# Graph layer: 5 and 4 gathered tiles by turns on TensorE, scatter over two column halves

### Which function is being tuned?

```python
h = relu(layernorm(x))                       # 6250 x 64
msg = relu(h[src] + edge_attr)               # 206250 x 64: the gather
agg = segment_sum(msg, dst, num_segments=6250)   # the scatter
out = x + relu((h + agg) @ W1 + b1) @ W2 + b2
```

### Which lines change?

In the repeated turns TensorE takes 5, 4, 5, 4 tiles of the four chunks in place of 4 each, and GpSimd 8, 9, 8, 9; turn 0 has one tile more on TensorE, the last three turns are as before. In the scatter the even tiles of a chunk go to columns 0 to 63 of the array and PSUM partitions 0 to 63, the odd ones to columns 64 to 127 and partitions 64 to 127. `agg` and `w1` get 128 partitions; the odd half of `agg` starts at zero, and the first layer, contracting over 128 rows, adds the halves. Three buffers of the start share memory with others, and the load of the indices now waits for the sum of the slot's old chunk, where it waited for its gathers.

```diff
-PE_TILES = (4, 4, 4, 4)
-PE_FIRST = (3, 4, 4, 4)
+PE_TILES = (5, 4, 5, 4)
+PE_FIRST = (3, 4, 5, 4)
 PE_LAST = ((4, 4, 4, 4), (3, 4, 3, 4), (3, 3, 2, 2))
...
-        agg = sb("agg", [D, AGG_COLS])
-        w1_sb = sb("w1_sb", [D, D])
+        agg = sb("agg", [2 * D, AGG_COLS])
+        w1_sb = sb("w1_sb", [2 * D, D])
...
             for r in range(TILES_PER_CHUNK):
-                hot, cols = hots(r, r in (0, TILES_PER_CHUNK - 1))
-                last = nc.tensor.matmul(bank[0:D, cols], msg[u][:, r, :], hot, start=(r == 0),
-                                        stop=(r == TILES_PER_CHUNK - 1))
+                ends = r < 2 or r >= TILES_PER_CHUNK - 2
+                half = slice(r % 2 * D, r % 2 * D + D)
+                hot, cols = hots(r, ends)
+                last = nc.tensor.matmul(bank[half, cols], msg[u][:, r, :], hot, start=(r < 2),
+                                        stop=(r >= TILES_PER_CHUNK - 2))
             last.then_inc(signal, 1)
...
-                for u in range(h * PAIR, end):
-                    sp.wait_ge(gathered[u], 16 * pool_through(t - 1, u) if isinstance(t, int) else
-                               t * (16 * pool_tiles(1, u)) + 16 * (pool_tiles(0, u) - pool_tiles(1, u)))
+                sp.wait_ge(summed, t * SLOTS + (end - SLOTS))
                 sp.dma_start(idx_pair[h][:, :, :], src_t[:, rows, :]).then_inc(idx_loaded[h], 16)
-
-                sp.wait_ge(summed, t * SLOTS + (end - SLOTS))
                 sp.dma_start(edge_pair[h][:, :, :, :], edges_t[:, rows, :, :]).then_inc(edge_loaded[h], 16)
...
             pool.wait_ge(iota_made, 4)
+            nc.gpsimd.memset(agg[D:2 * D, :], 0.0).then_inc(odd_half_zeroed, 1)
+            pool.wait_ge(odd_half_zeroed, 1)
...
                 nc.vector.tensor_tensor(agg[:, bass.ds(base, WIN)], agg[:, bass.ds(base, WIN)],
-                                        ps[u % 2][0:D, 0:WIN], ALU.add).then_inc(accumulated, 1)
+                                        ps[u % 2][:, 0:WIN], ALU.add).then_inc(accumulated, 1)
```

More of the change, by code:

```diff
@@ L212, in build @@
         base_f = sb("base_f", [P, N_CHUNKS])
-        rel_0 = sb("rel_0", [P, N_CHUNKS, TILES_PER_CHUNK], I32)
         rel = sb("rel", [P, N_CHUNKS, TILES_PER_CHUNK], I32)
@@ L229, in build @@
         onehot = [sb(f"onehot{u}", [P, TILES_PER_CHUNK, WIN]) for u in range(SLOTS)]
-        src_k = sb("src_k", [P, P * PE_MAX], I32)
         key_h = sb("key_h", [P, P * PE_MAX], F16)
-        src_c = sb("src_c", [P, N_CHUNKS, PE_MAX], I32)
         cand_mask = sb("cand_mask", [P, N_CHUNKS * PE_MAX, CAND])
@@ L242, in build @@
         keyhot = [sb(f"keyhot{i}", [P, KEY_BLOCKS, P * PE_MAX], F16) for i in range(2)]
+        src_k = msg[2].rearrange("p r d -> p (r d)")[:, 0:P * PE_MAX].bitcast(I32)
+        src_c = msg[1].rearrange("p r d -> p (r d)")[:, 0:N_CHUNKS * PE_MAX].bitcast(I32).rearrange(
+            "p (c r) -> p c r", r=PE_MAX)
+        rel_0 = keyhot[1][:, :, :].rearrange("p a e -> p (a e)")[:, 0:2 * N_CHUNKS * TILES_PER_CHUNK].bitcast(I32) \
+            .rearrange("p (c r) -> p c r", r=TILES_PER_CHUNK)
         quot_k = [keyhot[0][:, 2 * i:2 * i + 2, :].rearrange("p a e -> p (a e)").bitcast(F32) for i in range(2)]
@@ L280, in build @@
         zeros_made = sem("zeros_made")
+        odd_half_zeroed = sem("odd_half_zeroed")
         place_step = sem("place_step")
@@ L461, in _ @@
             sp.dma_start(b1_sb[:, :], b1).then_inc(weights_loaded, 16)
-            sp.dma_start(w1_sb[:, :], w1).then_inc(weights_loaded, 16)
+            for half in range(2):
+                sp.dma_start(w1_sb[half * D:(half + 1) * D, :], w1).then_inc(weights_loaded, 16)
             sp.dma_start(w2_sb[0:D, :], w2).then_inc(weights_loaded, 16)
@@ L622, in _ @@
                                  ACT.Copy, scale=0.0, bias=1.0).then_inc(ones_made, 1)
-            act.wait_ge(weights_loaded, 16 * 5)
+            act.wait_ge(weights_loaded, 16 * 6)
             for t in EARLY_TURNS:
@@ L837, in _ @@
             chunk(0, 3, since=3)
+            dve.wait_ge(odd_half_zeroed, 1)
             nc.vector.memset(agg[0:D, 0:MARGIN], 0.0)
@@ L844, in _ @@
                     chunk(t, u)
-            dve.wait_ge(weights_loaded, 16 * 5)
+            dve.wait_ge(weights_loaded, 16 * 6)
             for t in EARLY_TURNS:
@@ L906, in _ @@
                         block = bass.ds(b * BLOCK + MARGIN, BLOCK)
-                        nc.vector.tensor_tensor(agg[:, block], agg[:, block], ps[0][0:D, 0:BLOCK], ALU.add).then_inc(g_accumulated, 1)
+                        nc.vector.tensor_tensor(agg[:, block], agg[:, block], ps[0][:, 0:BLOCK], ALU.add).then_inc(g_accumulated, 1)
                         dve.wait_ge(g_accumulated, done + 1)
@@ L994, in _ @@
                         pe.wait_ge(flag_ready, 1)
-                        pe.wait_ge(weights_loaded, 16 * 5)
+                        pe.wait_ge(weights_loaded, 16 * 6)
                         pe.wait_ge(ones_made, 1)
```

### What did one profiled run look like?

How to read it: one execution, slowest core, us unless ns; L and a number is a source line. 1 busy time by engine, 2 the same in 40 slices (tenths; PEclk the granted TensorE clock), 3 DMA queues, 4 the chain that set the end, 5 groups by cost and what they waited for, 6 DMA issues and landing times.

```text
span 1601.0 us, 29189 instructions
## 1 busy us (share of the span) xinstructions
PE 1551.3 (97%) x10219; PEld 880.5 (55%) x10219; DVE 1008.3 (63%) x2296; ACT 143.9 (9%) x171; POOL 1222.8 (76%) x1138
## 2 busy tenths in 40 slices
PE   3999999999999999999999999999999999999994
PEld 2555555555555555555555555555555555555553
DVE  8766566666666566666666666666666666576451
ACT  5000000000000000000000000000000000011010
POOL 5777777777777777777777777777777777777774
PEclk9999999999999999999999999999999999999995
DMA  6222222222222222221222222222222222222220
GB/s 223 60 52 79 79 51 79 62 68 80 53 80 80 51 81 55 77 81 51 81 72 60 80 52 79 81 53 80 57 74 81 53 79 79 53 82 67 68 81 22
DMA packets 67082, 115.15 MB, mean 72 GB/s; under 512 B 29730, under 2 KB 32802, under 8 KB 66930
## 3 DMA queue, kind: packets, MB, share of 16 engines
q1 hardware_dynamic: 30050, 75.85, 14.3%
q0 software_dynamic: 36000, 36.94, 11.5%
q10 hardware_dynamic: 1008, 2.06, 0.4%
HBM read 111.41 MB, written 3.34 MB: 72 GB/s over the span
## 4 chain that ended last, share of the span: by engine, by line
PE 88%; POOL 6%; issue 2%; DVE 1%; ACT 1%; DMA 0%; POOLq 0%; DVEq 0%
PE ps_cand L950 76%; PE ps L380 12%; POOL gath L346 6%; ACT agg L602 1%; PE ps L418 0%; DMA src_k<-src_keys 0%; DVE row_sum L696 0%; DVE row_ssq L703 0%; ACT table_hi L596 0%; PE ps L403 0%; DVE xh L389 0%; DVE xh L712 0%; PE ps L927 0%; ACT xh L409 0%; DMA gath<-h_table,idx_pair 0%
## 5 line engine op out<-in xcount | busy, mean ns | idle before, releaser
L346 POOL DMA_INDIRECT gath<-h_table,idx_pair x1125 | 1212.7, 1078 | 349.0 <-issue 329.1
L950 PE MATMUL ps_cand<-table_hi,keyhot 128*128 128x448 f16 x3409 | 1203.5, 353 | 0.0
L950 PE MATMUL ps_cand<-table_lo,keyhot 128*128 128x448 f16 x3409 | 1202.2, 353 | 0.0
L773 DVE TENSOR_TENSOR picked<-ps_cand,cand_mask 128x448 f32<-128x448 f32 x487 | 298.9, 619 | 534.7 <-PE ps_cand L950 526.4
L950 PEld LDWEIGHTS ps_cand<-table_hi,keyhot 128*128 128x128 f16 x3409 | 333.7, 98 | 312.6 <-issue 4.9
L950 PEld LDWEIGHTS ps_cand<-table_lo,keyhot 128*128 128x128 f16 x3409 | 333.8, 98 | 300.1 <-issue 0.6
L780 DVE TENSOR_REDUCE gath<-picked 128x64 f32<-128x448 f32 x487 | 266.6, 609 | 0.0
L681 DVE TENSOR_SCALAR keyhot<-key_pair,key_iota 128x512 f16<-128x512 f16 (+2 forms) x868 | 246.7, 350 | 8.0 <-issue 7.0
L386 ACT ACTIVATE msg<-xh 128x832 f32<-128x832 f32 x124 | 111.5, 899 | 1427.8 <-DVE xh L799 1427.8
L380 PEld LDWEIGHTS ps<-onehot,msg 128*64 128x64 f32 x3224 | 199.8, 139 | 46.4 <-issue 46.4
L380 PE MATMUL ps<-onehot,msg 128*64 128x20 f32 (+1 forms) x3224 | 217.2, 217 | 0.0
(11 more groups left out here) (56 smaller groups left out, 77.3 us busy)
## 6 DMA issues: line engine op xcount, KB each, us to landing
edge_pair<-edges_t SPq DMA_DIRECT2D x62, 832.0 KB, 4.4
gath<-h_table,idx_pair POOLq DMA_INDIRECT x1125
key_pair<-key_table SPq DMA_DIRECT2D x62, 256.0 KB
h_table<-xh SPq DMA_DIRECT2D x7, 224.0 KB, 2.0
x_b<-x_cols SPq DMA_DIRECT2D x1, 1568.0 KB
out<-x_sq SPq DMA_DIRECT2D x6, 224.0 KB, 5.5
idx_pair<-src_t SPq DMA_DIRECT2D x62, 13.0 KB, 1.7
xh<-x_rows ACTq DMA_DIRECT2D x4, 224.0 KB, 5.3
```

The costliest lines, as they stand in the source:

```text
L346: nc.gpsimd.indirect_dma_start(out=gath[u][:, r, :], out_offset=None, in_=h_table, in_offset=bass.IndirectOffsetOnAxis(ap=idx[u][:, r:r + ...
L773: nc.vector.tensor_tensor(picked[i][:, :, :], ps_cand[buf][:, 0:D * CAND].rearrange("p (d b) -> p d b", b=CAND), mask.to_broadcast([P, D, ...
L950: last = nc.tensor.matmul(bank[:, 0:D * CAND], keyhot[u % 2][:, a, i * P:(i + 1) * P], half[:, a, :, :].rearrange("p d b -> p (d b)"), sta ...
```

### How long did it take before?

| | before |
|---|---|
| time, median of 3 runs | 1602.69 us (1602.56 to 1603.46) |
| profiled execution: its time / its span | 1602.94 us / 1601.0 us |
| PE busy (share of the span) | 1551.3 us (97%) |
| PE weight load busy | 880.5 us (55%) |
| VectorE busy | 1008.3 us (63%) |
| GpSimd busy | 1222.8 us (76%) |
| ScalarE busy | 143.9 us (9%) |
| chain that ended last | PE 88%, GpSimd 6%, issue 2% |
| of it, candidates (line 950) / scatter (line 380) | 76% / 12% |

### Did it help?

Slower: a run takes 3.5% more time than it did.

The kernel with the change takes 1658.58 us (median of 8 runs, 1656.48 to 1661.1) against 1602.9 us before (1602.56 to 1603.74, 8 runs): ratio 1.0347, 95% interval 1.0335 to 1.0358. It is slower by 3.5%.

The account below looks back on a forecast made before the run. The prediction took TensorE to bound the kernel throughout the turns: 1602.7 us, plus 146 us for 55 added candidate tiles, minus 68 us for the scatter's overlapping halves, is about 1680 us, range 1632 to 1748 us.

Parts of the forecast that it names:

- The 55 tiles moved to it: Candidate matmuls on TensorE: two more tiles in each of 27 turns and one in turn 0, 2.65 us each, +146 us.
- a bit over half of the ideal: Scatter on TensorE: overlapping column halves give back 0.55 us a chunk, -68 us; the ideal was 0.88 us, 109 us.
- fewer gathers free nothing: GpSimd: losing as many gathers as TensorE gains tiles frees nothing, since the chain does not wait for GpSimd.
- the later load of the indices would cost nothing: GpSimd's new idx wait, some ten us later in a pair: slack over 1 us a chunk and two chunks' lead hold it.
- The way to a faster kernel that was thought strongest: Scatter: halves hide each other's load latency, 17 ns a pass; 162 us back, 1586 us; chance of over 0.2% faster 0.05.

### Why the kernel became slower, and where the prediction was right

The forecast was 1680 us (1632 to 1748), slower; measured were 1658.58 us. Direction and mechanism were right, and the time lies inside the range; one term was sized too small, and what else happens in the two stages at the ends was left out.

The main cause is that the change puts more work on the engine that already bounds the kernel than it takes off it. TensorE was busy without a pause through the turns (the traces before and after name no wait of it from 100 to 1410 us), and a gathered tile costs it 14 matmuls of 0.19 us, 2.65 us. The 55 tiles moved to it were forecast at +146 us; with the tiles moved and the old scatter kept the kernel took 1738.29 us in its one run, +135 us. In the 27 repeated turns alone that kernel spends 1478.3 us against 1335.2 us before, +143.1 us for 54 tiles, 2.65 us each, as forecast; the rest is the ends.

The column halves are a gain, and were given too little. The forecast took 0.55 us off each scatter of 1.76 us, "a bit over half of the ideal", because 26 weight loads might share one path. They don't, in effect: before, 26 loads start 58 ns apart; after, they start in pairs at that same pitch, so that the 12 loads of the odd tiles are hidden behind the 14 of the even ones. 12 x 58 ns is 0.70 us, and the scatter went from 1.76 to 1.05 us. That is the step that was off, a mis-sized term: 124 x 0.70 = 87 us in place of 68. With the halves alone, and 4 tiles on TensorE as before, the kernel took 1509.14 us, ratio 0.9413: 94 us faster than before, of which 75.6 us in the repeated turns (108 scatters of 0.70 us) and the rest at the ends. +143.1 - 75.6 = +67.5 us is just what the two together measure in the turns, where the forecast's terms (54 x 2.65 - 108 x 0.55) come to +83.7 us: 16 of the 21 us between forecast and measurement.

That the gain is overlap of neighbours is shown by order: with all even tiles of a chunk ahead of all odd ones, same halves and same matmuls, 0.50 of the 0.70 us a chunk went again and the kernel took 1712.27 us (one run). The Trainium skill (TensorEngine Tiling (Array Packing), Key Properties) says that different tiles of the array can load weights and multiply in parallel; the trace agrees, with loads on the mean 30 ns apart for 58 ns.

At the two ends the sum had only the added tile and the scatters. Ahead of the first scatter the kernel lost 6.3 us: 2.65 us are the tile added to turn 0. Most of the other 3.6 us comes with every variant: 3.3 us with the halves alone, where no tile is added (81.4 against 78.1 us), and 3.4 us beyond the added tile with the tiles alone and the old scatter. So it belongs to neither; which of the change's other edits makes it was not taken apart.

Behind the last repeated turn it gained 15.7 us, more than its 16 scatters can give (11 us), though the lower clock took 5.6 us there. In that stage the kernel before hung on GpSimd, whose gathers were 53.4% of the chain of waits, and TensorE waited 18.5 us for the last windows. 126 of its 1125 gathers were still to start as the stage began; in the kernel after 113 were. It is tempting to put that down to the 55 gathers moved away, and with the tiles moved and the old scatter kept the stage was 13.7 us shorter (174.0 against 187.7 us, 112 gathers to go). But with the halves alone, and all 1125 gathers, it was 21.7 us shorter (166.0 us, 115 to go). So GpSimd is ahead in every variant, with fewer gathers or not, and what put it there is open; the gains at this end don't add, as those of the turns do. The forecast had said that fewer gathers free nothing: the turns bear it out, and for the end it stays open. That the end hangs on something else than the turns could be read from the page before, where 6% of the chain is on GpSimd.

That the later load of the indices would cost nothing was right. GpSimd waited 99.6 us in 600 us for it with the new split, and VectorE never waited for a gather in that stretch; with the halves alone, where a chunk is shortest for its 9 gathers, the time was 1509.14 us with the later load and 1506.79 us with the earlier one, with overlapping intervals and the same 1259.6 us in the repeated turns. The way to a faster kernel that was thought strongest, a fourfold gain from two halves, did not come: two halves at an unchanged pitch can hide at most the loads of one of them, and the mean pitch fell by a factor of 1.9.

### What carries over to other kernels?

When an engine is full, price a change term by term on that engine, and do not spend a saving in advance: the kernel with the scatter over two halves alone was 94 us faster, and filling the room with more gathered tiles cost more than that, to spare an engine that was not what the turns waited for. A run of matmuls with 64 stationary columns that is bound by its weight loads, as this fp32 scatter was, can be sent to alternate halves of the array; interleave the halves in program order, for with one half behind the other only 0.20 of the 0.70 us were left. The saving is what the smaller half holds (here 12 of 26 loads), so share the tiles out evenly. Look at the chain of waits stage by stage: an engine with 6% of the whole chain was over half of it in the last 12% of this kernel, and a sum that uses only the steady turns misses that.

### What did the runs show of the hardware?

Weight loads of 128x64 fp32 in one column half started 58 ns apart. When neighbours went to different halves they started in pairs, 7 ns inside a pair and some 58 ns from pair to pair, 30 ns on the mean, with each load's own duration unchanged at 138 ns. The hand-over into the scatter was 0.37 us of idle weight path either way, also with 26 loads in evens-first order. With the evens first, 0.20 us of overlap a chunk remained, more than one junction of neighbours would give at 58 ns a load: the first load and the first matmul of the odd half started ahead of the last three of the even half, which precede them in program order. The Trainium skill (TensorE: Matmul & The Clock Gate, Architectural detail: the array is 16× 32×32, not 1× 128×128) says that TensorE's queue can pull weight loads ahead of matmuls in flight. The trace agrees in that loads leave program order, here by three loads; a matmul of the odd half went with them.

In the last stage of the kernel after, three short waits of TensorE (0.85 to 1.4 us) and the 14 small matmuls behind each were followed by 3 to 7 us at a granted clock of 0.50, or 1.2 GHz, in which candidate matmuls started 0.37 us apart in place of 0.19 us. After a fourth wait of that kind, of 0.84 us, the granted clock stayed at 1.00.
